# Reordering the setup of an attention and feed-forward kernel, and pairing the tiles of its last loop

**Profile.** How to read it: one execution, slowest core, us unless ns; L and a number is a source line. 1 busy time by engine, 2 the same in 40 slices (tenths; PEclk the granted TensorE clock), 3 DMA queues, 4 the chain that set the end, 5 groups by cost and what they waited for, 6 DMA issues and landing times.

```text
span 732.8 us, 17610 instructions
## 1 busy us (share of the span) xinstructions
PE 679.0 (93%) x5834; PEld 416.6 (57%) x5834; DVE 579.0 (79%) x1355; ACT 497.9 (68%) x1151; POOL 348.0 (47%) x568
## 2 busy tenths in 40 slices
PE   6959699999999999899999999999889999999994
PEld 3435466667667667666766766766434444444441
DVE  5778788788888888778888888887678888888863
ACT  4668567566666666487787787787756766667671
POOL 2156356556556556365465565564413343343431
PEclk9988999999999999899999999999999999999998
DMA  8977133533433433314425425424122323222231
GB/s 294 337 237 252 22 115 53 130 101 71 128 96 77 123 88 90 114 38 137 126 40 136 121 45 136 117 49 130 30 44 58 67 62 86 57 72 57 72 79 42
DMA packets 121332, 75.61 MB, mean 103 GB/s; under 512 B 103505, under 2 KB 106961, under 8 KB 121297
## 3 DMA queue, kind: packets, MB, share of 16 engines
q1 hardware_dynamic: 117968, 64.71, 34.0%
q0 software_dynamic: 3328, 10.49, 4.4%
HBM read 46.03 MB, written 4.19 MB: 69 GB/s over the span
## 4 chain that ended last, share of the span: by engine, by line
PE 30%; issue 19%; POOL 17%; ACT 13%; DVE 11%; DMA 4%; SPq 3%; POOLq 0%; ACTq 0%; DVEq 0%
PE bank L671 15%; PE bank L683 7%; POOL pr_all L1101 5%; POOL tA L1070 5%; POOL qrt L1073 4%; DMA tern<-in_wo 3%; ACT pr_all L892 3%; ACT win L861 2%; PE bank L592 2%; POOL cs_sb L1044 2%; DVE mx L1514 2%; DVE tB L1481 2%; DVE win L1488 2%; PE bank L666 2%; DVE x_all L1628 1%
## 5 line engine op out<-in xcount | busy, mean ns | idle before, releaser
L592 PE MATMUL bank<-vo,win 128*128 128x512 f16 x768 | 176.4, 379 | 0.4 <-DVE win L1488 0.4
L892 ACT ACTIVATE pr_all<-bank,nm,factors 128x96 f32<-128x96 f32 x256 | 106.9, 427 | 93.7 <-DVE nm L1517 93.7
L592 PEld LDWEIGHTS bank<-vo,win 128*128 128x128 f16 x768 | 73.2, 98 | 76.9 <-DVE win L1488 0.6
L671 PE MATMUL bank<-tern,xnT 128*128 128x512 bf16 x512 | 116.1, 380 | 0.0
L1070 POOL TENSOR_TENSOR tA<-tA,tB 128x256 f32<-128x256 f32 x64 | 49.6, 776 | 135.8 <-DVE tB L1481 135.8
L1488 DVE TENSOR_TENSOR win<-bank,win 128x512 f16<-128x512 f32 x64 | 44.2, 691 | 57.9 <-ACT win L861 57.9
L671 PEld LDWEIGHTS bank<-tern,xnT 128*128 128x128 bf16 x512 | 47.5, 98 | 60.1 <-issue 7.2
L1105 POOL TENSOR_TENSOR psplit<-pr_all,psplit 128x384 f16<-128x384 f32 x64 | 58.5, 914 | 48.3 <-ACT psplit L867 48.3
L540 PE MATMUL bank<-qcs,projw 128*128 128x128 f16 x768 | 75.7, 220 | 0.0
L1663 DVE SCALAR_TENSOR_TENSOR vo<-bank,small,vo 128x512 f32<-128x512 f32 x64 | 46.5, 748 | 27.0 <-ACT vo L955 15.7
L683 PE MATMUL bank<-tern,vo 128*128 128x512 bf16 x256 | 60.1, 379 | 0.8 <-ACT vo L990 0.8
(11 more groups left out here) (248 smaller groups left out, 1590.5 us busy)
## 6 DMA issues: line engine op xcount, KB each, us to landing
stage<-in_gate SPq DMA_DIRECT2D x16, 512.0 KB, 4.1
stage<-in_val SPq DMA_DIRECT2D x16, 512.0 KB, 4.8
stage<-in_outw SPq DMA_DIRECT2D x16, 512.0 KB, 5.6
tern<-in_wo SPq DMA_DIRECT2D x1, 4096.0 KB, 21.7
vo<-in_ctxT SPq DMA_DIRECT2D x3, 1024.0 KB, 9.1
stage<-in_uqT SPq DMA_DIRECT2D x1, 1536.0 KB, 15.2
vo<-in_ctxT SPq DMA_DIRECT2D x4, 256.0 KB, 4.7
pt_sb<-psplit SPq DMA_TRANSPOSE x64, 3.1
```

What stands on the lines that cost most here:

```text
L592: mm = nc.tensor.matmul(ps_out[:, :], ol[u % 2][:, q, j, :], vo[:, h, w, :], start=(h + w + q == 0), stop=(h == H - 1 and w == 1))
L671: mm = nc.tensor.matmul(ps[half][:, :], xqT[:, k, :], w[:, k, c * 512:(c + 1) * 512], start=False, stop=(k == KD - 1))
L892: ins = nc.scalar.activation(pr[u % 2][:, j * KW:(j + 1) * KW], ps_s[u % 2][:, j * KW:(j + 1) * KW], ACT.Exp, scale=sexp, bias=nm[u % 2][: ...
```

**Timings so far.**

| what | value |
|---|---|
| time, median of 3 runs | 732.91 us (732.71 to 733.98) |
| the profiled execution: its own time, its span | 734.55 us, 732.8 us |
| TensorE busy | 679.0 us (93%) |
| VectorE busy | 579.0 us (79%) |
| ScalarE busy | 497.9 us (68%) |
| GpSimd busy | 348.0 us (47%) |
| granted TensorE clock, mean | 0.98 of full speed |
| load of W_o, issue to landing | 21.7 us |

**Computes.**

```python
x = x + xattn(_layernorm(x), ctx_2048, itok, W_kvc, W_dq, W_uq, W_qr, W_uk, W_kr, W_uv, W_o)
x = x + ffn(_layernorm(x), gate_w, gate_b, val_w, val_b, out_w, out_b)

# xattn, as two sequences of 1024 queries in the source's shapes
kv_c, q_c = kv @ W_kvc, q @ W_dq                       # 128 and 192 wide
q_nope, q_rope = q_c @ W_uq, _rope(q_c @ W_qr)
k_nope, v, k_rope = kv_c @ W_uk, kv_c @ W_uv, _rope(kv_c @ W_kr)
scores = (q_nope . k_nope + q_rope . k_rope) / sqrt(192)
good = (k_ids <= seg) & (k_ids >= seg - 8)
out = softmax(where(good, scores, -1e30)) @ v @ W_o

# ffn: bit_linear quantizes x to 8 bits by token and w to -1, 0, 1
y = bit_linear(silu(bit_linear(x, gate_w, gate_b)) * bit_linear(x, val_w, val_b), out_w, out_b)
```

**Modification.** W_o is loaded in four parts with a semaphore each. ScalarE splits groups 0 to 2 of the folded queries, squares part 0, splits group 3, and then squares parts 1 and 2; before, it squared three quarters between groups 1 and 2. VectorE moves its square of the last quarter and the scale of W_o behind all four groups, and the score factors behind the scale. TensorE computes the edges ahead of the totals. Rotary keys alternate between two pairs of PSUM banks, some constants are made in another order, and TensorE's feed-forward loop handles two tiles in a pass.

```diff
+        kr_banks = ((ps_s[1], ps_pt), (ps_out, ps_prep))
...
-            sp.dma_start(wo_sb, wo.rearrange("(h p) n -> p h n", p=P)).then_inc(S["wo_ld"], 16)
+            for c in range(4):
+                sp.dma_start(wo_sb[:, 4 * c:4 * c + 4, :],
+                             wo.rearrange("(h p) n -> p h n", p=P)[:, 4 * c:4 * c + 4, :]).then_inc(S[f"wo_ld{c}"], 16)
...  TensorE, rotary keys and setup
-                wait(pe, S["kr_mul"], 2 * b)
+                wait(pe, S["kr_mul"], 2 * (b - 1))
...
-            totals(0, slice(1, 5))
-            query_product(1, range(1, GH))
-
             pe.wait_ge(S["pool_const"], 6)
-            pe.wait_ge(S["scale_step"], 1)
             for n in range(2):
                 mm = nc.tensor.matmul(ps_ol[:, 32 + n * T:32 + (n + 1) * T], sel[:, n, :], seg_s[:, :], start=True, stop=True)
             mm.then_inc(S["edge_ps"], 1)
+            totals(0, slice(1, 5))
+            query_product(1, range(1, GH))
             query_product(2)
             query_product(3)
...  TensorE, feed-forward loop
-                with pe.Fori(2, T - 1) as t:
-                    ffn(t)
+                with pe.Fori(1, T // 2 - 1) as i:
+                    ffn(2 * i)
+                    ffn(2 * i + 1)
+                ffn(T - 2)
                 ffn(T - 1, last=True)
...  ScalarE, in and behind the loop over groups g
-                if g == 1:
-                    act.wait_ge(S["wo_ld"], 16)
-                    square(ternf[:, 0:8192], 1, 0, (0, 2048, 4096))
-                    xT_out(0)
+                if g == 2:
+                    act.wait_ge(S["wo_ld0"], 16)
+                    square(ternf[:, 0:2048], 1, 0)
+            act.wait_ge(S["wo_ld1"], 16)
+            square(ternf[:, 2048:4096], 1, 0, to=2)
+            xT_out(0)
+            act.wait_ge(S["wo_ld2"], 16)
+            square(ternf[:, 4096:6144], 1, 0, to=4)
...  GpSimd, ahead of the gathers of x for tiles 1 to 15
-            pool.wait_ge(S["wo_ld"], 16)
+            for c in range(4):
+                pool.wait_ge(S[f"wo_ld{c}"], 16)
...  VectorE, in and behind the loop over groups g
-                if g == 1:
+                if g == 2:
                     dve.wait_ge(S["x0_ld"], 16)
                     stats(0, S["bn_done"], S["aggr_done"], S["veps_done"])
                     wdq_low()
                     norm(0, S["rstd_ready"], S["xn_ready"])
-                    dve.wait_ge(S["wo_ld"], 16)
-                    square_too(ternf[:, 6144:8192], 1, 0, 6)
-                    score_factors()
-                    dve.wait_ge(S["squared_too"], 3)
-                    dve.wait_ge(S["squared"], 6 + 1 + 3)
-                    scales(1, slice(0, 1))
-                    stepped_s(nc.vector.tensor_tensor(undo[:, 0:1], inv[:, 0:1], inv[:, 4:5], ALU.mult))
-                    x_low(0)
+            dve.wait_ge(S["wo_ld3"], 16)
+            square_too(ternf[:, 6144:8192], 1, 0, 6)
+            x_low(0)
+            dve.wait_ge(S["squared_too"], 3)
+            dve.wait_ge(S["squared"], 6 + 1 + 3)
+            scales(1, slice(0, 1))
+            stepped_s(nc.vector.tensor_tensor(undo[:, 0:1], inv[:, 0:1], inv[:, 4:5], ALU.mult))
+            score_factors()
```

More of the change, by code:

```diff
@@ L269, in build @@
         sgv, mh4 = small[:, 12:14], small[:, 14:14 + FC]
-        names = """const_ld seg_ld first_ld0 first_ld1 first_ld2 first_ld3 krw_ld ctx_ld1 ctx_ld2 ctx_ld3 kvw_ld uq_ld uk_ld uv_ld wo_ld x0_ld x_ld qw_ld cs_ld st_ld bias_ld stored
+        names = """const_ld seg_ld first_ld0 first_ld1 first_ld2 first_ld3 krw_ld ctx_ld1 ctx_ld2 ctx_ld3 kvw_ld uq_ld uk_ld uv_ld wo_ld0 wo_ld1 wo_ld2 wo_ld3 x0_ld x_ld qw_ld cs_ld st_ld bias_ld stored
             pool_const zeros sort_step rank_done onehot_ready perm_ps idx_ready seg_ready edge_ps
@@ L421, in _ @@
                 pe.wait_ge(S["kv_ev"], b + 1)
-                wait(pe, S["kr_mul"], 2 * b)
+                wait(pe, S["kr_mul"], 2 * (b - 1))
                 if b == 0:
                     pe.wait_ge(S["krw_ld"], 16)
-                nc.tensor.matmul(ps_s[1][:, :], kr_sb[:, 0, :], kv_cT[:, b * LK:(b + 1) * LK], start=True, stop=True)
-                nc.tensor.matmul(ps_pt[:, :], kr_sb[:, 1, :], kv_cT[:, b * LK:(b + 1) * LK],
+                straight, swapped = kr_banks[b % 2]
+                nc.tensor.matmul(straight[:, :], kr_sb[:, 0, :], kv_cT[:, b * LK:(b + 1) * LK], start=True, stop=True)
+                nc.tensor.matmul(swapped[:, :], kr_sb[:, 1, :], kv_cT[:, b * LK:(b + 1) * LK],
                                  start=True, stop=True).then_inc(S["kr_ps"], 1)
@@ L495, in output_products @@
                 pe.wait_ge(S["uv_ld"], 16)
-                pe.wait_ge(S["wo_ld"], 16)
+                for c in range(4):
+                    pe.wait_ge(S[f"wo_ld{c}"], 16)
                 pe.wait_ge(S["uqk_ev"], 2 * NG)
@@ L1006, in _ @@
             nc.gpsimd.memset(sel[:, :, :], 0.0).then_inc(S["pool_const"], 1)
+            pool.wait_ge(S["pool_const"], 2)
+            nc.gpsimd.affine_select(out=identf[:, :], in_=identf[:, :], compare_op=ALU.not_equal, fill=1.0, base=0,
+                                    pattern=[[-1, P]], channel_multiplier=1).then_inc(S["pool_const"], 1)
             nc.gpsimd.iota(gpos_i, pattern=[[P, T]], base=0, channel_multiplier=1)
@@ L1011, in _ @@
             nc.gpsimd.iota(iota_i, pattern=[[1, LK]], base=0, channel_multiplier=0).then_inc(S["pool_const"], 1)
-            pool.wait_ge(S["pool_const"], 3)
-            nc.gpsimd.affine_select(out=identf[:, :], in_=identf[:, :], compare_op=ALU.not_equal, fill=1.0, base=0,
-                                    pattern=[[-1, P]], channel_multiplier=1).then_inc(S["pool_const"], 1)
             for n in range(2):
@@ L1205, in _ @@
                 nc.vector.memset(rows_of[32 * n:32 * n + 32, 1 - n % 2:2 - n % 2], 0.0)
-            dve.wait_ge(S["pool_const"], 4)
-            nc.vector.tensor_copy(iota[:, :], iota_i)
-            nc.vector.tensor_copy(identb[:, :], identf[:, :])
+            dve.wait_ge(S["pool_const"], 3)
             nc.vector.tensor_copy(identh[:, :], identf[:, :])
-            nc.vector.tensor_copy(bpos[:, :], bpos_i[:, :])
-            nc.vector.tensor_copy(val_c[:, :, 0], gpos_i[:, :])
             dve.wait_ge(S["seg_ld"], 16)
@@ L1223, in _ @@
             stepped(nc.vector.tensor_scalar(val_c[:, :, 1], seg_i[:, :], -1.0, float(LK + LOOKBACK), ALU.max, ALU.min))
+            dve.wait_ge(S["pool_const"], 4)
+            nc.vector.tensor_copy(iota[:, :], iota_i)
+            nc.vector.tensor_copy(val_c[:, :, 0], gpos_i[:, :])
             stepped(nc.vector.scalar_tensor_tensor(out=key_c[:, :], in0=val_c[:, :, 1], scalar=float(LQ), in1=lpos_i[:, :],
@@ L1248, in _ @@
             sort_batch(0)
-            dve.wait_ge(S["const_ld"], 32)
+            nc.vector.tensor_copy(identb[:, :], identf[:, :])
+            nc.vector.tensor_copy(bpos[:, :], bpos_i[:, :])
             for b in range(BATCH):
@@ L1255, in _ @@
                 dve.wait_ge(S["kr_ps"], b + 1)
-                nc.vector.tensor_tensor(kropeT[:, kb], ps_s[1][:, :], cosn_sb, ALU.mult).then_inc(S["kr_mul"], 1)
+                if b == 0:
+                    dve.wait_ge(S["const_ld"], 32)
+                straight, swapped = kr_banks[b % 2]
+                nc.vector.tensor_tensor(kropeT[:, kb], straight[:, :], cosn_sb, ALU.mult).then_inc(S["kr_mul"], 1)
                 wait(dve, S["kr_ready"], b)
-                nc.vector.tensor_tensor(pt_sb[:, :], ps_pt[:, :], sinn_sb, ALU.mult).then_inc(S["kr_mul"], 1)
+                nc.vector.tensor_tensor(pt_sb[:, :], swapped[:, :], sinn_sb, ALU.mult).then_inc(S["kr_mul"], 1)
                 dve.wait_ge(S["kr_mul"], 2 * b + 2)
```

**Effect.** Change in run time: +0.51%.

| | before | after |
|---|---|---|
| time, median of 6 runs | 733.23 us (732.71 to 734.75) | 737.63 us (736.88 to 737.93) |
| the profiled execution: its own time, its span | 734.55 us, 732.8 us | 737.45 us, 735.7 us |
| ratio of times, 95% interval | | 1.0051 (1.0035 to 1.0067) |
| tile 0 begins | 80.15 us | 85.75 us |
| the two together: span less the start of tile 0 | 652.65 us | 649.95 us |

The setup became 5.6 us longer. The two spans differ by only 2.9 us: in this pair of traces the part behind tile 0 took 2.7 us less. By the medians the loss is 4.4 us, inside the interval of the ratio.

A forecast was written before the change was run, and what follows sets the result against it. The prediction took the setup to be bounded by W_o's landing at 46.7 us, then GpSimd's gathers until 67.4 us and staged keys. It summed 732.9 - 2.9 (setup) - 0.4 (loop) to about 729.7 us, range 727.9 to 731.6.

The forecast's parts named there:

- ScalarE and VectorE get rid of work behind the landing of W_o, and the first half of the output products begins 4 us sooner: Setup: with less work behind W_o's landing at 46.7 us, the first half begins some 4 us earlier, not all reaching tile 0.
- GpSimd waits for the whole of W_o and then gathers until 67.4 us: Setup, GpSimd: all of W_o must land before fifteen gathers of x, until 67.4 us; only then are first keys staged.
- A group's product costs what it cost in the rows before: Setup, TensorE's folded queries: unstated assumption that product durations stay as before; no size given.
- The changes in the sort and the rotary keys end ahead of the landing of W_o and give nothing: Setup: sort and rotary key changes end before W_o lands, so they give no gain.
- Behind the staged keys VectorE has the same 2.6 us of work, and the second half of the output products begins near 71.2 us: Setup, VectorE: keys staged about 68.3 us, then 2.6 us of key and latent work; second half near 71.2, before 74.1.
- its sum, 732.9 - 2.9 - 0.4: Whole kernel: 732.9 us less 2.9 for the earlier second half and 0.4 for fewer loop passes, about 729.7 us.
- The second half takes what it took: End of setup: the second half's 2.9 us earlier start shifts tile 0 and all behind it; its unchanged length was assumed.
- the forecast gain: End of setup: second half of the output products begins 2.9 us earlier, shifting tile 0 and all behind it.
- Each gather takes as long as before: Setup, GpSimd: fifteen gathers of x, one every 1.26 us or so, ending at 67.4 us.
- The strongest way to be slower: Setup: loads, earlier duplicates and weight pieces compete with W_o and gathers, which end some 5 us later; 735.0 us; slower 0.06.
- Half as many passes of TensorE's loop save 0.4 us: Feed-forward loop: a pass through the loop's end costs 0.07 us (0.40 against 0.33); halving passes gives about 0.4 us.

**Why the prediction was wrong.**

The main cause: the change put the statistics of tile 0 behind the third group of folded queries on VectorE, and GpSimd has to take their reciprocal root (a 128x1 value, here the root) before it may issue the fifteen gathers of x. TensorE's clock made it worse, as it fell to half while that group was made. The root came at 49.08 us in place of 45.19, the gathers at 50.83 in place of 46.97, and tile 0 at 85.75 in place of 80.15. With the statistics put back behind the second group, and all else left as changed, the kernel took 733.17 us where the changed kernel took 737.63 and the kernel before 733.57. Of the 5.6 us of tile 0, 3.0 are the later start of the second half of the output products; the other 2.6 are the last four of these products, which TensorE made at half clock.

Point by point:

- *ScalarE and VectorE get rid of work behind the landing of W_o, and the first half of the output products begins 4 us sooner.* Right as a mechanism: the squares of W_o left the chain of waits. But VectorE's low halves of the first eight products began at 63.67 us against 63.48 before, as the folded queries came at half clock. With that clock held up by filler work they began at 60.19 us, 3.3 us sooner, and with the statistics put back too at 59.87, 3.6 us sooner, near the forecast.
- *GpSimd waits for the whole of W_o and then gathers until 67.4 us.* This step failed. The prediction took the landing of W_o as the only thing that starts the gathers, and looked at what releases GpSimd, not at what stands ahead in its own order. The moved statistics feed an instruction that stands there. The Trainium skill, page "PSUM — Partial Sum Buffer", section "Engine vs sequencer instructions", states that the queues of ScalarE, VectorE and GpSimd are strictly first in, first out. By that the moved statistics hold back all fifteen gathers, and the trace agrees: GpSimd was idle for 10.71 us ahead of the root and issued the first gather 0.19 us behind it. The last part of W_o had landed 3.4 us before that gather, at 47.4 us. With the statistics put back the gathers started at 47.85 us.
- *A group's product costs what it cost in the rows before* (not said, but every step rests on it). Also missed. In the changed kernel TensorE waited 1.04 us for the totals (the sums of squares that give the scales), and 2.2 us after it had resumed the granted clock fell to 0.50, until about 62.7 us; the folded queries ended 4.9 us later. With that wait filled by repeated products the clock stayed at 1.00 until they were done, and the kernel took 734.62 us, 3.0 us less. Of the root's delay of 3.9 us, 2.7 went with the clock, and 1.2 stayed with the order. But with the statistics put back the root came at 44.20 us though the queries ran at half clock: the clock delays the root only where the root stands behind them.
- *The changes in the sort and the rotary keys end ahead of the landing of W_o and give nothing.* Missed too, as they stand ahead of the wait after which the clock fell. That wait was 0.33 us before. TensorE came to it 0.1 us sooner than before (35.57 for 35.70 us), and the sums it waits for came 0.66 us later (36.55 for 35.89), as ScalarE's squares were held by the load of W_qr (31.50 for 30.79 us). This is read from the rows; none of these changes was put back alone.
- *Behind the staged keys VectorE has the same 2.6 us of work, and the second half of the output products begins near 71.2 us.* Mis-sized. In the changed kernel this work took 3.4 us (73.66 to 77.08), with GpSimd still at its own work on keys and rotary halves beside it. With the wait filled and the statistics back the gathers ended at 68.9 us, not 67.4, the same work took 3.4 us, and the half began at 73.27. The prediction's own 68.3 and 2.6 us give 70.9, not 71.2, and its sum, 732.9 - 2.9 - 0.4, gives 729.6, not 729.7.
- *The second half takes what it took* (the whole gain at its start is passed on to tile 0). Missed, by the clock again. Once VectorE waits for the keys, TensorE waits for VectorE, and the clock falls: the last four output products took 6.32 us in place of 3.70 in the changed kernel. With both faults mended (wait filled, statistics back) they still took 5.40 us and the time was that of before, ratio 1.0004. Only with filler products in this wait too did the forecast gain appear in part, ratio 0.9966.
- *Each gather takes as long as before.* The stretch of fifteen gathers took 21.9 us against 20.5, as the two that were held up took longer (2.81 and 1.85 us; before, 1.84 and 1.49). The strongest way to be slower that was named was a stretch that ends 5 us later by contention. It did end 5.3 us later (72.7 for 67.4), but 3.9 of that is the late start, so contention has at most 1.4 us. That its 735.0 us came nearer the outcome was luck.
- *Half as many passes of TensorE's loop save 0.4 us.* Wrong: the 0.40 us bias product stands in the middle of a pass, and the one behind the loop's end was the 0.33 us one, with no gap ahead of it. With the loop put back to one tile in a pass the kernel took 737.97 us, and two tiles 23.33 us as in the changed kernel.

What stays open: the feed-forward stage took 0.7 us more than before (176.5 for 175.8 us from the bias product at 550.46, before at 548.23, to the start of the last result), with 23.33 us for two tiles in place of 23.20. It isn't the paired loop. What made it was not tried; it is small against the 5.6 us of the setup. With only the statistics put back, the slowest of ten executions was traced (735.27 us, median 733.17), so how much of its gain is a clock that held in the others is open too. Nor was it traced why the attention stage took less in the changed kernels than in the one trace of before.

**What to carry to other kernels.**

Before an instruction is moved, follow its result to every engine that takes it, and ask what stands behind the taker in that engine's order: here a 128x1 value held back fifteen gathers of 256 KB. A duration of TensorE from the rows before holds only while the engine stays as busy as it was; where a change makes another engine faster or slower, look for the new waits of TensorE and price the products behind them at both clock levels. An earlier result that only lengthens a wait may bring nothing: with the wait filled and the statistics back the second half started 0.8 us earlier than before and the time was that of before.

**What the runs showed of the hardware.**

The granted clock fell to half while TensorE was working without a gap: in the changed kernel at 38.8 us, 2.2 us after a wait of 1.04 us had ended, and it stayed low through 11 us of unbroken matmuls. The length of the wait alone doesn't decide it: before, a wait of 1.09 us at 29 us left the clock at 1.00 for the next 18 us, and one of 1.74 us ahead of the last four output products left it there too, where with the statistics put back a wait of 1.86 us in the same place was followed by 0.50. All three kernels with a wait of 1.0 to 1.5 us ahead of the totals lost the clock within 3 us, and all three in which it was filled kept it until the queries were done; in these three a load that the totals wait for had also ended 0.5 to 1.2 us sooner. The Trainium skill, page "TensorE: Matmul & The Clock Gate", section "What's actually happening", states that half rate is the default and that activity releases it; the stretch from 38.8 to 50 us, by the profile busy all through at 0.50, is not what one expects from that sentence, and here the measurement decides.

Four products of 3.6 us in all, written to a bank that nobody reads, were the only edit between ratio 1.0004 and 0.9966, each measured against the kernel before in its own set of runs.
